# First FFN regrouped into 3 and 5 batches, preparations seven slots apart, experts' up weights split later

## The diff under test

Group 0 of the first FFN gets batches 0 to 2 and group 1 gets 3 to 7. By the formula `2 * cap // 256 + 7` the groups then have 31 and 47 tiles instead of 39 and 39, 78 together in both. Preparations begin every 7 slots, the experts at slot 42 instead of 50. The split of the experts' up weights moves from slots 6 to 12 to slots 20 to 23, and the cast of the down weights from 10 to 12; two waits on the counter of casts follow that new order.

```diff
-GROUPS = [[[0, 1, 2, 3], [4, 5, 6, 7]], [[0, 1, 2, 3, 4], [5, 6, 7]]]
+GROUPS = [[[0, 1, 2], [3, 4, 5, 6, 7]], [[0, 1, 2, 3, 4], [5, 6, 7]]]
...
-ATT_PERIOD, STAGGER, PREP_START = 16, 8, 21
+ATT_PERIOD, STAGGER, PREP_START = 16, 7, 21
 MAKE = ("make_q0", "make_k0", "make_k1", "make_q1")
-EXP_START = 50
-WEIGHTS = dict(last_a=0, high_a=1, low_a=3, last_e=6, high_e=8, high_down=10, low_e=12, high_s=14, low_s=22)
+EXP_START = 42
+WEIGHTS = dict(last_a=0, high_a=1, low_a=3, high_down=12, last_e=20, high_e=21, low_e=23, high_s=26, low_s=29)
...
                     if i == 0:
-                        pe.wait_ge(w_hi, 3)
+                        pe.wait_ge(w_hi, 2)
...
                 elif name == "low_e":
-                    dve.wait_ge(w_hi, 2)
+                    dve.wait_ge(w_hi, 3)
```

## The computation

```python
x = x + 0.5 * ffn(layernorm(x))      # x: 8 batches of 1024 tokens of 128 values
x = x + attn(layernorm(x))
x = x + 0.5 * ffn(layernorm(x))
# ffn: softmax router over 8 experts, the best 2 of each token, hidden width 176,
#      y = sum of weight * (silu((x@w1+b1) * (x@w3+b3)) @ w2 + b2), plus one shared expert
# attn: q, k from one silu projection; relu(q k^T / n)^2 v, gated, projected
```

## The kernel as it stood

| | |
|---|---|
| median of 3 runs | 1168.98 us (1168.01 to 1173.39) |
| profiled execution: own time, span | 1167.01 us, 1165.2 us |
| TensorE (PE) busy | 1016.6 us, 87% |
| VectorE (DVE) busy | 736.8 us, 63% |
| ScalarE (ACT) busy | 550.3 us, 47% |
| GpSimd (POOL) busy | 527.8 us, 45% |
| chain that ended last | PE 78%, DVE 9%, issue 4%, DMA 3% |

### Its profile

The page is one execution under the profiler, slowest core; times in us unless marked ns, Lnnn a source line. Parts: engine busy times, 40 slices in busy tenths (PEclk is TensorE's granted clock), DMA queues, the critical chain, the costliest instruction groups (busy, mean ns, idle before and its releaser), DMA issues.

```text
span 1165.2 us, 20470 instructions
## 1 busy us (share of the span) xinstructions
PE 1016.6 (87%) x5812; PEld 832.0 (71%) x5812; DVE 736.8 (63%) x2429; ACT 550.3 (47%) x1107; POOL 527.8 (45%) x552
## 2 busy tenths in 40 slices
PE   2667589989998889999999999999997989799950
PEld 2556468979998756666676666676666978799950
DVE  6786878764578737578566564746635665455763
ACT  3222135646776454445453535444442555477730
POOL 1177555550377265442213040504050677777772
PEclk9787789999999999999999999999998999899985
DMA  9211223334454111110000010100211233433675
GB/s 372 94 48 48 78 82 100 110 116 130 133 163 143 60 50 37 30 35 14 24 10 29 3 35 1 35 3 28 65 34 32 82 91 90 123 108 112 212 219 183
DMA packets 65006, 97.82 MB, mean 84 GB/s; under 512 B 13985, under 2 KB 48162, under 8 KB 64226
## 3 DMA queue, kind: packets, MB, share of 16 engines
q1 hardware_dynamic: 47618, 60.95, 16.7%
q0 software_dynamic: 17280, 35.56, 9.6%
HBM read 50.96 MB, written 49.48 MB: 86 GB/s over the span
## 4 chain that ended last, share of the span: by engine, by line
PE 78%; DVE 9%; issue 4%; DMA 3%; SPq 2%; POOL 2%; ACT 2%; POOLq 0%; DVEq 0%; ACTq 0%
PE accs L649 19%; PE rp L487 6%; PE rp L489 5%; PE rp L488 5%; PE rp L596 4%; PE rp L598 4%; PE rp L597 4%; PE m L493 3%; PE rp L540 3%; PE accs L613 3%; PE accs L614 3%; PE rp L586 3%; PE rp L541 3%; PE m L692 2%; PE accs L493 2%
## 5 line engine op out<-in xcount | busy, mean ns | idle before, releaser
L1319 POOL DMA_INDIRECT xs<-xn,idx x256 | 250.9, 980 | 440.1 <-DVE idx L1065 322.3
L649 PE MATMUL accs<-ua,vf 128*128 128x512 f32 x512 | 236.5, 594 | 0.0
L1364 POOL DMA_INDIRECT yg<-ys,row x128 | 122.7, 959 | 130.1 <-DMA ys<-yo 65.2
L1343 POOL DMA_INDIRECT ys<-vf,ids x156 | 150.7, 966 | 47.6 <-issue 46.4
L649 PEld LDWEIGHTS accs<-ua,vf 128*128 128x128 f32 x512 | 95.6, 190 | 82.6 <-issue 76.0
L1169 DVE TENSOR_TENSOR es_l<-rp,es_h 128x256 fp32r<-128x256 f32 x156 | 65.8, 422 | 129.9 <-ACT u L788 122.1
L856 ACT ACTIVATE ua<-rp 128x1024 f32<-128x1024 f32 x64 | 65.5, 1023 | 140.8 <-PE rp L489 132.1
L596 PE MATMUL rp<-wb,es_h 128*128 x312 | 117.4, 376 | 5.9 <-issue 5.2
L781 ACT ACTIVATE es_h<-rp 128x256 fp32r<-128x256 f32 x156 | 59.7, 383 | 101.4 <-PE rp L598 94.4
L597 PE MATMUL rp<-wb,es_l 128*128 x312 | 103.5, 332 | 0.0
L598 PE MATMUL rp<-wb,es_h 128*128 x312 | 103.2, 331 | 0.0
(11 more groups left out here) (201 smaller groups left out, 2504.2 us busy)
## 6 DMA issues: line engine op xcount, KB each, us to landing
xld<-xs SPq DMA_DIRECT2D x78, 130.0 KB
xld<-xs SPq DMA_DIRECT2D x78, 128.0 KB
ys<-yo SPq DMA_DIRECT2D x78, 128.0 KB
yz<-ys SPq DMA_DIRECT2D x32, 256.0 KB, 4.5
X<-x SPq DMA_DIRECT2D x8, 512.0 KB, 16.3
xs<-xn,idx POOLq DMA_INDIRECT x256
out<-X SPq DMA_DIRECT2D x16, 256.0 KB
ys<-vf,ids POOLq DMA_INDIRECT x156, 2.8
```

Of the source, the lines that this page charges most:

```text
L649: last = mm(acc[k].t, vf[:, cut], half(ua[m % 2], s), start=(j == 0), stop=(j == KT - 1))
L1319: gp.indirect_dma_start(out=xs[g.k], out_offset=at, in_=xn_tile(i, t, g.width), in_offset=None)\
L1343: gp.indirect_dma_start(out=ys[TILES[f][m][0].k], out_offset=at, in_=tile(leaving(m), k), in_offset=None)\
L1364: gp.indirect_dma_start(out=yg[:, at % 4, q, j, :], out_offset=None, in_=ys[g.k], in_offset=place)\
```

## Expected

No engine was taken as full before the experts start, and PE as the limit once tiles run beside preparations. The terms -20 - 2 + 4 - 3 + 2 = -19 gave 1150 us, range 1137 to 1163.

## Measured

Slower: a run takes 0.8% more time than it did.

The kernel became slower: 1177.68 us in the median (1176.64 to 1181.69, 7 runs) against 1168.16 us of the kernel before (7 runs too), a ratio of 1.008 with a 95% interval of 1.0055 to 1.0105. The profiled execution has a span of 1175.0 us, 9.8 us more than before.

The account below looks back on a forecast made before the run.

Parts of the forecast that it names:

- Preparations advance about every 23 us before the experts start, bound by chains through VectorE and ScalarE: Before the experts: no engine is full, PE waits in each preparation for DVE and ACT chains; one preparation about every 23 us.
- The first load near 120 us, 25 us earlier: Experts' start: moves ahead by about one preparation, as slot 42 lies just behind batch 3's placing; first load was 144.8 us.
- Splitting the weights later costs nothing: Up weights: their wait leaves the front of batch 0, their splitting returns near slot 20; nothing counted for that.
- Seven tiles per preparation, 28 us, and batch 7 placed 20 us earlier, near 222 us: Preparations beside tiles, PE the limit: seven tiles instead of eight, about 28 us each; batch 7 near 222 instead of 241.8.
- Group 1 waits for the whole scatter, a loss of 4 us, with one more tile begun: Group 1's first tile: loads resume 22 us after batch 7's placing instead of 18, losing 4; one more tile begun, 2 us.
- Combining group 0 earlier wins 3 us, the fifth combination costs 2: Experts' end and attention: earlier combining takes part of PE's idle time, 3 us; a fifth combination in attention costs about 2.
- The sentence on the other side, 1176 us: Slower case: preparations beside tiles still 31 us, group 1's wait some 15 us, DVE held in attention; chance of slower 0.05.

## Review

### Why the prediction was wrong

The main cause of the loss is the spacing of seven slots, and through it the order of the work. A step's slot number also decides what stands ahead of it on its engine. At seven slots VectorE runs the next batch's norm and the last batch's routing weights ahead of the shared expert's second product, for which the down projection waits, and PE runs the next batch's first turn (the transposes of its norm) ahead of the down projection. With the steps renumbered so that nearly the old order stood at seven slots, the changed kernel took 1166.0 us instead of 1177.7. With eight slots put back (and the experts at slot 49) it took 1168.5 us, against 1167.8 us of the kernel before. With seven slots alone (and the experts at slot 44) the kernel before took 1183.8 us. With the first turn moved one slot later on PE alone, the changed kernel took 1193.2 us: between 40 and 150 us VectorE waited 12.3 us for transposed halves, a wait that is not in its list of that stretch before or after the change. The Trainium skill, "Trainium Architecture — The Big Picture", section "Inside one NeuronCore", says that each engine has its own instruction stream and that the engines synchronize only through semaphores. The trace agrees with it in this: the move on PE left VectorE's order as it was, and the 12.3 us came up there as a wait.

The steps of the prediction, one by one (a batch is placed when its first scatter starts):

- *Preparations advance about every 23 us before the experts start, bound by chains through VectorE and ScalarE.* That PE waits on such chains was read rightly, and this is why fewer slots could win nothing there. The failed step is that seven slots would leave the pace as it was: from batch 1 to batch 2 it became 25.3 us, and with the spacing of seven put alone into the kernel before (and the experts' start moved to slot 44) batch 3 was placed 9.8 us later.
- *The first load near 120 us, 25 us earlier.* The first tile started at 144.3 us instead of 146.9, 2.6 us earlier. Slot 42 does lie just behind the placing of batch 3, but that placing fell at 136.9 us and not near 120. Two things moved it by 16 us: the order, with the 9.8 us just named, and 6.0 us for the table of group 0 (VectorE's work on where each expert's rows begin). With three batches in the group, the table comes one preparation earlier and delays batch 3 instead of batch 4. The chain after shows it ahead of batch 3's second product (start, length):

```profile
116.92 0.08 DVE cnt L1102
...
122.68 0.28 DVE row L1155 x2
122.95 1.14 DVE sbf L1087
```

  These 6.0 us (122.95 - 116.92) were not in the sum at all. They stay with the old order at seven slots too, where batch 3 follows batch 2 by 29.8 us (23.9 us before the change) and the first tile starts at 138.8 us.
- *Splitting the weights later costs nothing.* The two passes of 3.1 us now stand between the batches 0 and 1, but with the early split put back the changed kernel placed batch 3 at 136.8 us and took 1178.9 us. In the kernel before, the late split alone measured a ratio of 1.0022 (0.9998 to 1.0045). So leaving it out did little harm.
- *Seven tiles per preparation, 28 us, and batch 7 placed 20 us earlier, near 222 us.* Batch 7 was placed at 254.5 us, 12.7 us later. This term is 33 us off, more than the whole error of the forecast (-19 against +9.5 us): batch 3 was 16 us late, and the batches behind it made good 3.4 us, with a mean of 29.6 us from batch 4 to batch 7 ((254.5 - 165.7) / 3) against 30.7 before. Nor do the 20 us follow from the prediction's own paces: four preparations of 28 us behind batch 3 at 120.8 us end at 232.8 us, 9 us earlier.
- *Group 1 waits for the whole scatter, a loss of 4 us, with one more tile begun.* Right: the load came 22.8 us behind the placing of batch 7 (22 had been forecast), behind the last scatter, and PE began the tile 24.8 us behind the placing, where it had been 20.0. The tile that had been begun by then was worth 3.2 us where 2 had been put. What was left out is the slow restart: behind PE's wait of 7.4 us two tiles took 8.0 us instead of 4.8, with a granted clock of 0.50 from 280 to 285 us.
- *Combining group 0 earlier wins 3 us, the fifth combination costs 2.* It won more: between the 67th tile and the attention's first `ua` (ScalarE's first pass over its scores) the lag fell from 17.5 to 10.4 us, 7.1 us. Most of it lies behind the start of the last tile, from where that `ua` followed by 22.8 us instead of 28.5. In every run with groups of 3 and 5 it was 22.8 us, and in the two other runs with groups of 4 and 4 it was 28.6; That `ua` waits for the last tile's store, and ahead of it VectorE made 18 additions of group 0's results in this stretch before and none after. The fifth combination cost nothing that can be seen: from the first `ua` to the end it was about 755 us in both.
- The sentence on the other side, 1176 us, came near the time by chance, as it named other causes: preparations of 31 us beside tiles (29.6) and a hold of VectorE in the attention (none). Its longer wait for group 1 did come, though with some 5 us more than before and not as the main part. The loss of pace by order was not among them.

The measured terms add up: batch 7 later by 12.7, the longer wait 4.8, the tile begun by then -3.2, the slow restart 3.2, the end of the experts -7.1 and the rest -0.6 make the 9.8 us of the span.

With the order repaired, the change as a whole is worth a ratio of 0.9974 (0.9956 to 0.9993), some 3 us and not 19. Batch 7 is placed at 247.4 us, still 5.6 us later than before, and the 34th tile begins at 279.1 us instead of 269.8; at the attention 2.2 us of that are left (412.4 against 410.2 us), as the end of the experts wins back the rest.

### What to carry to other kernels

Where a list of slots fixes the order on every engine, changing the distance between overlapping items can also reshuffle what stands ahead of what: write down one period of each engine's order before and after, and look for steps that now stand ahead of something another engine waits for. Repair the order on all engines together: here, with one step moved back on TensorE alone, the kernel took 15.5 us more. And an empty slot has no length: a pace that chains set does not rise because fewer slots are given to it, and a table or a weight pass moved out of one interval turns up in another. Compare lateness at the same piece of work, here the same tile, and not in the same stretch of time.

### What the runs showed of the hardware

After the change PE waits for the first tile of group 1 from 271.9 to 279.3 us. From 260 to 275 us the granted clock was 1.00 of full speed, from 275 to 280 us 0.53, and from 280 to 285 us, with PE at work again, 0.50, the lower of its two levels (1.2 and 2.4 GHz); from 290 us it was 1.00 again. The window from 280 to 285 us after (busy us of PE, PEld, DVE, ACT, POOL with their instructions, then clock, DMA share, GB/s):

```profile
280.00:285.00 5.00, 4.97 (x20) 4.91 (x21) 1.69 (x4) 1.14 (x4) 0.00 (x0) 0.50 0.53 165
```

And before, where PE was busy 18.2 of the 20 us ahead:

```profile
280.00:285.00 5.00, 5.00 (x41) 4.96 (x40) 2.73 (x7) 3.58 (x12) 0.00 (x0) 1.00 0.35 111
```

PE counts as busy for practically the whole window in both, with 20 matmuls against 41, so the busy share alone hides that part of the loss.
